# Constant matmuls in TensorE's empty stretches, and the window masks put into PSUM earlier, in a small decoder block

### Which function is being tuned?

```python
x = x + attn(layernorm(x))             # 8 heads, 2 key/value heads, window of 32 tokens, biases, one sink logit
x = x + xattn(layernorm(x), ctx, ctx)  # 16 heads of width 8, 512 keys, softmax
x = x + ffn(layernorm(x))              # router softmax, top 2 of 8 experts, 128 -> 2*256 -> 128
# attn:   mask = (j <= i) & (j > i - WIN); scores = where(mask, q k^T / sqrt(HD), FP16_MIN)
#         m = max(scores.max(-1), sink); e = exp(scores - m); attn = e / (e.sum(-1) + exp(sink - m))
# xattn:  p = softmax(q k^T / sqrt(8)); out = p v
# ffn:    (clip(up) + 1) * gate * sigmoid(1.702 * gate), weighted by the two largest router scores
```

### Which lines change?

A function `keep_clock(bank, n)` multiplies the constant slots of `kparts` (set to ones by GpSimd) `n` times: 128x128 against 128x512, bf16, into a PSUM bank whose content nobody reads afterwards. Eleven such products run into bank 0 ahead of everything else, as soon as the ones are set. In the cross-attention's steps 3 to 8, after the row scores, there are twelve (step 3) or two (steps 4 to 8) into bank 6, once both halves of `x1` are there. `scores1` loses its mask matmuls to a function `masks1`: batch 0's go between the transpose and the queries, batch 1's ahead of `outputs1(0)`, where they wait for batch 0's score banks to be read.

```diff
+            def keep_clock(bank, n):
+
+                for _ in range(n):
+                    mm(psb(bank), kparts[:, TERMS, 0:P], kparts[:, TERMS, 0:SK], start=True, stop=True)
...
-            def scores1(b):
+            def masks1(b):
 
                 pe.wait_ge(d_msk, 16)
-                pe.wait_ge(q1_ready, b + 1)
-                pe.wait_ge(ke_ready, b + 1)
-                pe.wait_ge(ko_ready[b], 1)
                 if b:
                     pe.wait_ge(sub_ready, 2 * b)
                 for r in range(PAIRS1):
                     mm(ps[:, r, 0:4 * 2 * WIN], identb, mask1, start=True, stop=False)
+
+            def scores1(b):
+
+                pe.wait_ge(q1_ready, b + 1)
+                pe.wait_ge(ke_ready, b + 1)
+                pe.wait_ge(ko_ready[b], 1)
                 for j in range(2):
...
+            pe.wait_ge(ones_ready, 1)
+            keep_clock(0, 11)
             pe.wait_ge(d_w1, 16)
             turn(0)
+            masks1(0)
             queries1(0)
             keys1(0)
             turn(1)
...
             keys1(1)
+            masks1(1)
             outputs1(0)
             outputs1(1)
...
                 scores(g)
+                if 3 <= g < LAG2:
+                    pe.wait_ge(x1_ready, B)
+                    keep_clock(6, 12 if g == 3 else 2)
```

### Where does the old version spend its time?

The page is one execution under the profiler, slowest core; times in us unless marked ns, Lnnn a source line. Parts: engine busy times, 40 slices in busy tenths (PEclk is TensorE's granted clock), DMA queues, the critical chain, the costliest instruction groups (busy, mean ns, idle before and its releaser), DMA issues.

```text
span 151.2 us, 3157 instructions
## 1 busy us (share of the span) xinstructions
PE 123.3 (81%) x1108; PEld 75.6 (50%) x1108; DVE 119.8 (79%) x303; ACT 80.3 (53%) x176; POOL 44.0 (29%) x85
## 2 busy tenths in 40 slices
PE   0199798646155999999998997999999996899962
PEld 0065487232011443443443543456787895788851
DVE  6533977779797989899999377564789998999973
ACT  3021822751030778888987678695455652655610
POOL 8260001007220122022021214244444562554530
PEclk9999999999855589999999999999999999999999
DMA  4999304846421751000000000000000000010001
GB/s 130 330 362 341 94 4 66 173 83 100 87 58 23 153 87 27 11 0 9 4 0 7 4 4 0 0 4 0 4 0 0 0 4 0 0 35 2 0 4 35
DMA packets 8255, 8.49 MB, mean 56 GB/s; under 512 B 808, under 2 KB 6320, under 8 KB 8240
## 3 DMA queue, kind: packets, MB, share of 16 engines
q1 hardware_dynamic: 7952, 7.47, 20.7%
q10 hardware_dynamic: 288, 0.82, 1.7%
HBM read 4.75 MB, written 0.26 MB: 33 GB/s over the span
## 4 chain that ended last, share of the span: by engine, by line
PE 50%; DVE 31%; issue 5%; ACT 5%; POOL 4%; DMA 2%; DVEq 0%; POOLq 0%; ACTq 0%
PE ps L1014 10%; PE ps L971 7%; PE ps L987 6%; PE ps L1029 5%; DVE m L748 5%; PE ps L1048 4%; PE ps L1032 4%; DVE big L729 4%; DVE big L710 3%; DVE xbo L740 3%; DMA xs<-x 2%; PE ps L859 2%; DVE xn L533 2%; ACT big L482 2%; DVE big L713 1%
## 5 line engine op out<-in xcount | busy, mean ns | idle before, releaser
L748 DVE TENSOR_REDUCE m<-ps 128x2 f32<-128x1024 f32 x32 | 38.1, 1222 | 3.5 <-PE ps L971 3.0
L457 ACT ACTIVATE pT<-ps 128x512 f32<-128x512 f32 x64 | 34.8, 598 | 7.8 <-PE ps L987 7.5
L313 POOL TENSOR_TENSOR big<-big 128x256 f32<-128x256 f32 x32 | 25.0, 781 | 33.4 <-DVE big L713 33.4
L971 PE MATMUL ps<-kst,qst 64*128 64x512 bf16 x64 | 20.4, 438 | 6.3 <-DVE m L748 5.2
L1029 PE MATMUL ps<-xnT,wexp 128*128 128x256 f32 x64 | 20.3, 398 | 1.7 <-DVE big L710 1.7
L987 PE MATMUL ps<-qst,kst 64*128 64x256 bf16 x128 | 20.8, 285 | 0.9 <-ACT pT L457 0.8
L1014 PE MATMUL ps<-pT,vaug 128*32 128x256 f32 x256 | 20.9, 399 | 0.0
L482 ACT ACTIVATE big<-ps,bup 128x256 f32<-128x256 f32 x32 | 15.0, 468 | 10.7 <-PE ps L1032 10.4
L486 ACT ACTIVATE big<-big 128x256 f32<-128x256 f32 x32 | 13.2, 414 | 11.7 <-DVE big L710 11.0
L1032 PE MATMUL ps<-xnT,wexp 128*128 128x256 f32 x64 | 19.0, 379 | 0.0
L1048 PE MATMUL ps<-wexp,big 128*128 128x128 f32 x128 | 17.2, 279 | 1.3 <-DVE xbo L740 1.3
(11 more groups left out here) (128 smaller groups left out, 146.5 us busy)
## 6 DMA issues: line engine op xcount, KB each, us to landing
wexp<-gu SPq DMA_DIRECT2D x1, 2048.0 KB, 11.3
kst<-kparts SPq DMA_DIRECT2D x16, 128.0 KB, 3.2
qst<-qparts SPq DMA_DIRECT2D x16, 64.0 KB, 2.4
ctx_sb<-ctxT ACTq DMA_DIRECT2D x1, 512.0 KB, 4.7
w<-pack SPq DMA_DIRECT2D x1, 412.0 KB, 5.5
w<-pack ACTq DMA_DIRECT2D x1, 290.0 KB, 3.4
xs<-x SPq DMA_DIRECT2D x2, 128.0 KB, 4.3
out<-xbo SPq DMA_DIRECT2D x2, 128.0 KB, 1.8
```

The costliest lines, as they stand in the source:

```text
L313: nc.gpsimd.tensor_tensor(gu3[:, n % 2, :], g1[:, n % 2, :], u3[:, n % 2, :], ALU.mult).then_inc(gu3_ready, 1)
L457: nc.scalar.activation(pT2[:, g % RING, 1 - k:4:2, :], psb(4 + k).rearrange("p (j q) -> p j q", j=2), ACT.Exp, scale=float(HD2) ** -0.5).t ...
L748: nc.vector.tensor_reduce(m2[:, qt, 2 * pair:2 * pair + 2], ps[:, s2_bank(g):s2_bank(g) + 2, :], AX.X, ALU.max, negate=True).then_inc(m2_r ...
L971: last = mm(psb(s2_bank(g) + s), qst[half, pair, b, qt * P:(qt + 1) * P], kst[half, pair, b * SK:(b + 1) * SK], start=True, stop=True)
```

### How long did it take before?

| what | value |
| --- | --- |
| median of 3 runs | 153.17 us (152.77 to 153.98) |
| the profiled execution's own time | 153.06 us |
| its span | 151.2 us |
| TensorE matmul busy | 123.3 us (81%), 1108 instructions |
| VectorE busy | 119.8 us (79%) |
| ScalarE busy | 80.3 us (53%) |
| GpSimd busy | 44.0 us (29%) |
| chain that ended last | PE 50%, DVE 31%, issue 5%, ACT 5%, POOL 4%, DMA 2% |
| row maxima L748 | 32 times, mean 1222 ns |
| mask matmuls L831 | 8 times |

### Did it help?

New time over old: 0.977, so faster.

The changed kernel takes 149.59 us (median of 4 runs, 149.39 to 150.64); the kernel before took 153.49 us beside it. The ratio is 0.977 with a 95% interval of 0.974 to 0.980. The profiled execution took 149.65 us, and its span is 147.8 us (151.2 before).

The account below looks back on a forecast made before the run. It took TensorE's half-speed chain from 6.8 to 13.9 us and the low clock from 40 to near 53.5 us, partly bound by VectorE's maxima, as the bounds: 153.2 - 2.4 - 0.3 - 1.5 = 149.0 us, range 147.5 to 151.0.

Parts of the forecast that it names:

- The start: 6.8 to 13.9 us: eleven products end near 6.4 us, TensorE then fast, batch 0's masks hidden; 2.4 us gained.
- the first transpose: Batch 0's transpose at 6.78 us, with TensorE already fast, gains 0.2 us.
- the two key products: In the first stretch, 0.96 us each at the low clock; each gains 0.4 us.
- the masks: Batch 0's masks, 1.01 us on the chain, move into ScalarE's 0.47 us copy wait and cost about 0.1 there.
- Batch 1's masks: Self-attention: 0.44 us on the chain goes into a 0.84 us wait, gaining 0.3 us.
- The fill: Cross-attention, from 40 us: added products keep TensorE fast; 1.5 us gained, less than TensorE's own gain as VectorE's maxima bind.
- the clock should hold: From 40 us: step 3's twelve products fill most of the 3.66 us idleness, so the clock does not fall.
- The 0.5 us that the forecast put around step 6: Where VectorE's maxima and step 6's scores follow each other, about 0.5 us gained.
- the 1.0 us forecast from step 9 to step 12: Value product falls from 1.01 to 0.57 us and row scores likewise; 1.0 us gained.
- the lead was kept, as forecast: After the second stretch TensorE's steady step, about 1.43 us, is unchanged, so all the gain is kept.
- The forecast way to slower: Clock falls in the fill anyway, twelve slow products delay step 4, pairs delay batch 1's queries; about 155 us; slower chance 0.03.

### Why was the prediction right, and where its steps were off?

The change does three things: it puts eleven products of constants ahead of TensorE's first work, it moves the self-attention's mask matmuls off the chain into earlier waits, and it puts products of constants into steps 3 to 8 of the cross-attention (the fill: steps 2 to 8, in which TensorE has little to do). "Lead" below is how much earlier an event comes in the profiled execution of the changed kernel than in that of the kernel before.

**Main cause.** The kernel gained 3.9 us by the medians (153.49 to 149.59 us; 3.5 by the ratio of 0.977) because TensorE's clock is up at 6.6 us, just ahead of the first data, and not at 12.9, because the masks left the chain, and because the low clock in the fill became short (3.4 us and not 13.6 in the profiled executions). Taken one at a time: the eleven products at the start alone gave a ratio of 0.990 (1.6 us), the moved masks alone 0.9945 (0.8 us), the products in the fill alone 0.994 (1.0 us). The product of the three is 0.978; the whole change measured 0.977.

**The forecast time** was 149.0 us, in a range of 147.5 to 151.0. Direction and range held; the gain forecast was 4.2 us.

**The start was sized right, in part because errors cancelled.** The forecast said that products from 1.7 us on would end before the first transpose and leave TensorE fast, for 2.4 us with the masks hidden in the wait for ScalarE's copy, and 0.3 us more for batch 1's masks. Products at the start and moved masks together, with no products in the fill, took 150.68 us against 153.31: 2.6 us. In the profiled executions the first queries went from 1.22 to 0.70 us, and the reduction of batch 0's maxima came 2.46 us earlier. The terms of the 2.4 us were met less well: the first transpose became 0.16 us shorter but started 0.18 us later; the two key products were to give 0.8 us and gave 0.57, because the next transpose then waited for VectorE; and the masks were to give 0.9, while the stretch from that transpose to the scores became 1.33 us shorter (1.85 to 0.52 us). With five products in place of eleven TensorE stood idle for 2.91 us before the data, the clock came up only at 11.2 us, the queries took 1.06 us, and the kernel took 151.58 us: a ratio of 0.990 to the kernel before, which is what the moved masks and the fill give by themselves (0.9945 x 0.994 = 0.989). So five early products gave nothing; whether for their number or for their early end is open. The Trainium skill, TensorE: Matmul & The Clock Gate, Part 1, says that "the default state is throttled, and activity releases the throttle"; the start agrees, with 0.44 us for one 512-column product at first and 0.23 us in step 3 (2.54 us for eleven).

**Batch 1's masks** were put at 0.3 us and gave 0.44: the lead grew from 2.46 us at the reduction to 2.90 at the cross-attention's first row scores. With the products at the start alone it stayed at 2.22 us over the same stretch.

**The fill was put at 1.5 us and gave about 1.0** (1.0 to 1.1 us alone; 0.8 to 1.1 as the difference that its absence makes). The step that failed is "the clock should hold". In the profiled execution it held where it fell before, at 40 us, and fell at 44.2 instead, for 3.4 us. Two things went wrong after that. The 0.5 us that the forecast put around step 6 was there (lead 3.43 us at its row maxima, 2.90 at the first row scores), and was lost again by step 9 (2.89): step 8's pair of added products ran at half clock, took 1.03 us and kept step 9 waiting behind it. With the clock up in another execution the same pair took 0.61 us, and step 9 waited for VectorE's maxima instead. Of the 1.0 us forecast from step 9 to step 12, 0.85 came (lead 3.74 us), and 0.50 of it went at step 13, which now waits 0.43 us for the DMA of the next group of maxima. SyncE issues it at 49.70 us, behind eight issues that began at 44.00; it is 3.22 us ahead of the kernel before, no more than the first group's DMA at 43.26 us was, so what TensorE gained in between did not reach it. With that DMA issued ahead of batch 1's queries the wait was gone from the trace, yet the kernel took 149.90 us, no less than the change, and 149.54 at the same mean clock (149.39 to 149.65 for the change): that the wait costs time is not shown. From step 13 on the lead was kept, as forecast (3.24 us there, 3.49 at the last expert products).

**What the forecast did not see: the low stretch has no fixed length.** It took the 13.6 us in the profile before for the kernel's habit. That execution had the highest mean clock of the kernel before, 0.955; others had as little as 0.919. If a mean clock c counts as 2(1 - c) of the span at half speed, that is 24.6 us. With the start alone, 2.2 us of lead at step 9 became 1.1 us at the end of the trace; but that execution, with 20.5 us of low clock over two value products at 1.08 us each, is set against the one with 13.6 us and one such product. The medians gave the start 1.6 us. Nor do the runs show that the parts help each other: their three ratios multiply to 0.978, and the whole measured 0.977 (0.974 to 0.980). In the profiled executions the fill's worth lies in steps 9 to 12, more than in the row scores of steps 4 to 8, whose 0.5 us was lost again by step 9.

**The forecast way to slower**, by added products that hold back step 4, did not happen: step 3's twelve ended at 37.0 us, 0.96 us before VectorE's maxima released step 4. A small version of it did, at step 9.

### What carries over to other kernels?

Where TensorE's first real work is on the chain and its clock starts low, give it harmless work until the data arrive: eleven products that ended at most 0.3 us ahead of the data were worth 1.6 us here, five that ended 2.9 us ahead nothing. Such work in a later gap should sit where nothing waits behind it, because it takes longer when the clock has fallen after all (1.03 us for a pair and not 0.61). And compare the length of low-clock stretches, over several executions, before a change is judged by one profile.

### What was not expected of the hardware?

- The page's clock row reads 9 from the first slice, in the kernel before too, while its queries took 1.22 us and later 0.68. The trace has no clock record before 12.91 us there, and the page counts that time as full speed. For the first microseconds the durations tell the clock, and the row doesn't.
- The same program gets different clocks in different executions: six executions of the change without its fill had mean clocks of 0.918 to 0.954 and took 149.95 us at the highest of them and 151.0 and 152.0 at the two lowest. The Trainium skill, TensorE: Matmul & The Clock Gate, Part 1, calls the moment at which the clock rises variable from run to run. The traces agree: in the four profiled kernels that begin with the eleven products, which run from 1.76 to 6.6 us in each, the first clock record begins at 6.62, 6.84, 7.01 and 7.20 us. By the count above, the six mean clocks stand for 13.6 to 24.5 us of low clock, so the length of the low stretch is variable too.
- The clock fell at 31 us in one run with TensorE idle for at most 1.2 us at a time since 24 us, and at 44.2 us in the change while TensorE was at work, after a gap of 2.06 us. It came back 4.7 us after step 9 began in the kernel before (53.86 - 49.12), and 7.8 us after (54.8 - 46.96) in the change without its fill.
